# Threshold search for expert choice with one expert's scores per partition and running values in PSUM

### What is the reference?

```python
scores = jax.nn.softmax(xf @ gate_w.T, axis=-1)      # (2368, 8)
vals, idx = jax.lax.top_k(scores.T, k)               # k = 2368 // 8 = 296
y = xf[flat_idx].reshape(k, n, d)
...
h = jax.nn.gelu(jnp.einsum('knd,nfd->knf', y, fc1s) + b1s, approximate=True)
out = (jnp.einsum('knf,ndf->knd', h, fc2s) + b2s) * kept_w[..., None]
xf = xf.at[flat_idx].add(out.reshape(k * n, d))
```

### What was edited?

The masked scores are transposed by TensorE to 88 partitions (8 experts x 11 pairs of tiles) x 222 scores. The rounds are still 15, now written out instead of looped: seven on the high 16 bits and eight on the low 16 bits, both as exact floats. A round counts with three one-scalar operations that compare and accumulate, one for each candidate, TensorE sums over the 11 partitions of an expert with a block mask, one operation turns the three sums into a digit, and one makes the next three candidates. The running value and the value ahead are kept in PSUM and updated during TensorE's sum. At the end the thresholds are spread over the partitions by a matmul and put together as integers. The masks are made by GpSimd, ahead of the power table; the eight bias transposes now come ahead of the rounds, and the weight transposes behind the sum of their round instead of ahead of it.

```diff
--- before.py
+++ after.py
@@ -880,20 +880,36 @@
     LAST = CAP - (NST - 1) * P
     rows_in = [P] * (NST - 1) + [LAST]
     FAR = 4095.0
-    ROUNDS = 15
+    HIGH_ROUNDS, LOW_ROUNDS = 7, 8
+    ROUNDS = HIGH_ROUNDS + LOW_ROUNDS
     NCAND = 3
+    LPE = NT // 2
+    LANES = NE * LPE
+    UNIT = 2.0 ** -16
+    weight_of = lambda i: float(4 ** (HIGH_ROUNDS - 1 - i)) if i < HIGH_ROUNDS else UNIT * 4 ** (ROUNDS - 1 - i)
 
 
     valid = sb("valid", [R, NT])
     valid1 = sb("valid1", [R, NT])
     sc = sb("sc", [R, NE, NT])
+    masked = sb("masked", [R, 2, NE, LPE])
+    bits = [sb(f"bits{v}", [LANES, GT], I32) for v in ("high", "low")]
+    part = [sb(f"part{v}", [LANES, GT]) for v in ("high", "low")]
+    ranked = sb("ranked", [LANES, GT])
+    over = [sb(f"over{k}", [LANES, GT], BF16) for k in range(NCAND)]
+    cnt = sb("cnt", [LANES, NCAND], BF16)
+    step_no = sb("step_no", [LANES, NCAND])
+    cand = [sb(f"cand{i}", [LANES, NCAND]) for i in range(2)]
+    passed = sb("passed", [LANES, NCAND])
+    digit = sb("digit", [LANES, 1])
+    same_a = sb("same_a", [LANES, NE, LPE])
+    same_b = sb("same_b", [LANES, NE, LPE])
+    same = sb("same", [LANES, NE, LPE], BF16)
+    ones_l = sb("ones_l", [LANES, R])
+    lone = sb("lone", [LANES, NE])
+    spoken = sb("spoken", [LANES, NE, 2])
+    told_i = sb("told_i", [R, NE, 2], I32)
     cur = sb("cur", [R, NE])
-    bits = sb("bits", [R, NCAND, NE], I32)
-    cand = sb("cand", [R, NCAND, NE])
-    over = sb("over", [R, NCAND * NE, NT], BF16)
-    cnt = sb("cnt", [R, NCAND * NE], BF16)
-    kept = sb("kept", [R, NCAND, NE])
-    most = sb("most", [R, NE])
     ones_b = sb("ones_b", [R, P], BF16)
     tri = sb("tri", [R, R], BF16)
     sel = sb("sel", [R, 2, NE, NT], BF16)
@@ -942,10 +958,13 @@
     pH = [ps(f"c_h{i}") for i in range(2)]
     pO = [ps(f"c_o{i}") for i in range(2)]
 
+    ahead = pY[0][0:LANES, 0:NCAND]
+    sofar = pY[0][0:LANES, NCAND:NCAND + 2]
+
     made, link = sem("made"), sem("link")
-    counted, reduced, summed, kept_made, most_made, cur_made, bits_made, cand_made = (
-        sem(n) for n in ("counted", "reduced", "summed", "kept_made", "most_made",
-                         "cur_made", "bits_made", "cand_made"))
+    sc_masked, turned, counted, summed, digit_made, cand_made, spoken_made, told_done = (
+        sem(n) for n in ("sc_masked", "turned", "counted", "summed", "digit_made", "cand_made",
+                         "spoken_made", "told_done"))
     routed = sem("routed")
     prefix_done, marks_made, hot_made, ids_done, tile_rows_made, to_gather_made, to_scatter_made = (
         sem(n) for n in ("prefix_done", "marks_made", "hot_made", "ids_done", "tile_rows_made", "to_gather_made",
@@ -1030,7 +1049,20 @@
             nc.gpsimd.iota(tile_no[:, :, :], pattern=[[0, NE], [1, NT]], base=0, channel_multiplier=0,
                            allow_small_or_imprecise_dtypes=True)
             nc.gpsimd.iota(row_no[:, :], pattern=[[0, 1]], base=0, channel_multiplier=1,
-                           allow_small_or_imprecise_dtypes=True).then_inc(made, 1)
+                           allow_small_or_imprecise_dtypes=True)
+            nc.gpsimd.iota(step_no[:, :], pattern=[[1, NCAND]], base=1, channel_multiplier=0,
+                           allow_small_or_imprecise_dtypes=True)
+            nc.gpsimd.memset(same_a[:, :, :], 1.0)
+            nc.gpsimd.memset(ones_l[:, :], 1.0).then_inc(made, 1)
+            pool.wait_ge(made, 2)
+
+            nc.gpsimd.affine_select(out=same_b[:, :, :], in_=same_a[:, :, :], compare_op=ALU.is_ge, fill=0.0, base=0,
+                                    pattern=[[-LPE, NE], [0, LPE]], channel_multiplier=1)
+            nc.gpsimd.affine_select(out=lone[:, :], in_=ones_l[:, 0:NE], compare_op=ALU.is_equal, fill=0.0, base=0,
+                                    pattern=[[-LPE, NE]], channel_multiplier=1).then_inc(made, 1)
+            pool.wait_ge(made, 3)
+            nc.gpsimd.affine_select(out=same[:, :, :], in_=same_b[:, :, :], compare_op=ALU.is_gt, fill=0.0, base=LPE,
+                                    pattern=[[LPE, NE], [0, LPE]], channel_multiplier=-1).then_inc(made, 1)
 
             def gather(e, par):
                 wait_alone(pool, const, to_gather_made, e + 1)
@@ -1102,22 +1134,28 @@
 
             def search_round(i):
 
-                pe.wait_ge(reduced, i + 1)
-                nc.tensor.matmul(pH[0][0:R, 0:NCAND * NE], ones_b[:, 0:R], cnt[:, :],
+                pe.wait_ge(counted, i + 1)
+                nc.tensor.matmul(pH[0][0:LANES, 0:NCAND], same[:, :, :].rearrange("p e t -> p (e t)"), cnt[:, :],
                                  start=True, stop=True).then_inc(summed, 1)
 
-            pe.wait_ge(made, 2)
-
-            with pe.Fori(0, ROUNDS - NF) as i:
-                search_round(i)
+            pe.wait_ge(sc_masked, 1)
+            for half in range(2):
+                mm = nc.tensor.transpose(pH[1][0:LANES, half * R:(half + 1) * R],
+                                         masked[:, half, :, :].rearrange("p e t -> p (e t)"), const.ident[0:R, 0:R])
+            mm.then_inc(turned, 1)
+            pe.wait_ge(made, 4)
             pe.wait_ge(b1_here, 16)
             for j in range(NF):
                 mm = nc.tensor.transpose(pO[0][:, j * NE:(j + 1) * NE], b1_rows[:, j * P:(j + 1) * P],
                                          const.ident[0:NE, 0:NE])
             mm.then_inc(b1_done, 1)
-            for n in range(NF):
-                weight_transposes(0, 0, 0, n)
-                search_round(ROUNDS - NF + n)
+            for i in range(ROUNDS):
+                search_round(i)
+                if i >= ROUNDS - NF:
+                    weight_transposes(0, 0, 0, i - (ROUNDS - NF))
+            pe.wait_ge(spoken_made, 1)
+            nc.tensor.matmul(pH[0][0:R, 0:2 * NE], ones_l[:, :], spoken[:, :, :].rearrange("p e v -> p (e v)"),
+                             start=True, stop=True).then_inc(told_done, 1)
             pe.wait_ge(routed, 2)
             nc.tensor.matmul(pH[0][0:R, 0:2 * NE * NT], tri[:, :], sel[:, :, :, :].rearrange("p a e t -> p (a e t)"),
                              start=True, stop=True)
@@ -1150,7 +1188,7 @@
                     mm.then_inc(yt_done, 1)
 
             row_transposes(0, 0, 0)
-            pe.wait_ge(made, 3)
+            pe.wait_ge(made, 5)
 
             def step(pe, e, half, par):
                 def next_weights(n):
@@ -1245,43 +1283,72 @@
                 dve.wait_ge(link, links[0])
 
             dve.wait_ge(made, 2)
-            nc.vector.memset(cur[:, :], 0.0).then_inc(cur_made, 1)
+            by_half = lambda a: a.rearrange("p (h t) -> p h t", h=2).unsqueeze(2).broadcast_to([R, 2, NE, LPE])
+            nc.vector.tensor_tensor(masked[:, :, :, :], scores[0:R, :, :].rearrange("p (h t) e -> p h e t", h=2),
+                                    by_half(valid[:, :]), ALU.mult).then_inc(sc_masked, 1)
+            nc.vector.memset(sofar, 0.0)
+            nc.vector.memset(reset[:, :], 1.0)
             for k in range(NCAND):
-                last = nc.vector.memset(bits[:, k, :], (k + 1) << 2 * (ROUNDS - 1))
-            last.then_inc(bits_made, 1)
-            nc.vector.memset(reset[:, :], 1.0)
+                nc.vector.memset(cand[0][:, k:k + 1], (k + 1) * weight_of(0))
             chained(nc.vector.tensor_scalar(valid1[:, :], valid[:, :], -1.0, None, ALU.add))
             nc.vector.memset(reset[:, :].rearrange("p (n t) -> p n t", t=NT)[:, :, 0:1], 0.0)
-            chained(nc.vector.tensor_tensor(sc[:, :, :], scores[0:R, :, :].rearrange("p t e -> p e t"),
-                                            every(valid[:, :], NE), ALU.mult))
-            chained(nc.vector.tensor_tensor(sc[:, :, :], sc[:, :, :], every(valid1[:, :], NE), ALU.add))
-            cur_i = cur[:, :].bitcast(I32)
-            flat_cand = cand[:, :, :].rearrange("p c e -> p (c e)")
-            with dve.Fori(0, ROUNDS) as i:
-                dve.wait_ge(cur_made, i + 1)
-                dve.wait_ge(bits_made, i + 1)
-                nc.vector.tensor_tensor(cand[:, :, :].bitcast(I32), every(cur_i, NCAND), bits[:, :, :],
-                                        ALU.bitwise_or).then_inc(cand_made, 1)
-                dve.wait_ge(cand_made, i + 1)
-                nc.vector.tensor_tensor(over[:, :, :].rearrange("p (c e) t -> p c e t", c=NCAND),
-                                        sc[:, :, :].unsqueeze(1).broadcast_to([R, NCAND, NE, NT]),
-                                        cand[:, :, :].unsqueeze(3).broadcast_to([R, NCAND, NE, NT]),
-                                        ALU.is_ge).then_inc(counted, 1)
-                dve.wait_ge(counted, i + 1)
-                with nc.allow_low_precision("counts up to NT are exact in bfloat16"):
-                    nc.vector.tensor_reduce(cnt[:, :], over[:, :, :], AX_X, ALU.add).then_inc(reduced, 1)
-                nc.vector.tensor_scalar(bits[:, :, :], bits[:, :, :], 2, None,
```

(66 more changed lines are left out.)

### What does the profiler show before the change?

The page is one execution under the profiler, slowest core; times in us unless marked ns, Lnnn a source line. Parts: engine busy times, 40 slices in busy tenths (PEclk is TensorE's granted clock), DMA queues, the critical chain, the costliest instruction groups (busy, mean ns, idle before and its releaser), DMA issues. The chain is left out here.

```text
span 1131.4 us, 18922 instructions
## 1 busy us (share of the span) xinstructions
PE 870.7 (77%) x5752; PEld 718.1 (63%) x5753; DVE 694.3 (61%) x1951; ACT 309.8 (27%) x783; POOL 405.4 (36%) x434
## 2 busy tenths in 40 slices
PE   3789999999999750439999983899997606999970
PEld 2778888888888640239999882777885404555440
DVE  3468888878888635868867741555553295444434
ACT  3233333333333200314435421333331100222210
POOL 1013332323323228347323421333443042556640
PEclk9889999999999865559999995899998756999995
DMA  5100111111000006012334314000000050222229
GB/s 173 54 24 9 41 33 41 40 40 39 13 12 18 9 19 227 30 68 95 109 102 139 88 13 99 9 13 11 16 17 17 19 157 29 81 77 81 81 62 256
DMA packets 48348, 69.66 MB, mean 62 GB/s; under 512 B 6785, under 2 KB 40019, under 8 KB 48293
## 3 DMA queue, kind: packets, MB, share of 16 engines
q1 hardware_dynamic: 39190, 50.07, 14.5%
q0 software_dynamic: 8192, 16.47, 5.6%
q10 hardware_dynamic: 910, 2.43, 0.9%
HBM read 50.75 MB, written 18.20 MB: 61 GB/s over the span
## 5 line engine op out<-in xcount | busy, mean ns | idle before, releaser
L2137 PE MATMUL t_g<-t_w_gu,t_xT 128*128 x176 | 68.5, 512 | 6.4 <-issue 3.8
L640 POOL TENSOR_SCALAR ve<-mv 111x2 f32<-111x2 f32 x33 | 7.2, 218 | 157.2 <-DVE mv L689 155.6
L2086 POOL DMA_INDIRECT pair_rows<-t_ow,t_tok_out x44 | 43.4, 987 | 49.2 <-DVE t_tok_in L2281 21.6
L2167 ACT ACTIVATE t_sg<-t_g 128x192 f32<-128x192 f32 x44 | 14.5, 330 | 158.5 <-PE t_g L2137 158.5
L1039 POOL DMA_INDIRECT yg<-y_rows,to_gather x24 | 24.6, 1027 | 90.4 <-issue 75.3
L387 PE MATMUL a_o<-PT,Vbd 74*128 74x296 f32 x132 | 50.1, 463 | 8.3 <-DVE OT_low L746 7.6
L653 POOL TENSOR_TENSOR shared<-shared,sinv 111x444 f32<-111x444 f32 x33 | 30.8, 947 | 69.4 <-DVE sinv L736 69.4
L2080 POOL DMA_INDIRECT t_xg<-x_rows,t_tok_in x44 | 42.8, 972 | 32.6 <-DVE t_tok_in L2281 20.4
L1217 ACT ACTIVATE h_whole<-c_h,b1T 128x296 f32<-128x296 f32 x64 | 32.2, 504 | 73.5 <-PE c_h L2341 73.3
L744 DVE CAST OT_high<-a_o 128x296 fp32r<-128x296 f32 x66 | 30.5, 462 | 34.9 <-PE a_o L387 34.9
L1063 POOL DMA_INDIRECT acc_rows<-ow,to_scatter x24 | 38.0, 1581 | 28.5 <-DVE ow L1385 21.7
(11 more groups left out here) (375 smaller groups left out, 2668.0 us busy)
## 6 DMA issues: line engine op xcount, KB each, us to landing
fc_rows<-in_L_ffn_fc1s_dram SPq DMA_DIRECT2D x8, 1024.0 KB
fc_rows<-in_L_ffn_fc2s_dram SPq DMA_DIRECT2D x8, 1024.0 KB
x_in<-in_x_dram SPq DMA_DIRECT2D x10, 648.0 KB
y_rows<-shared SPq DMA_DIRECT2D x11, 198.0 KB, 2.1
acc_rows<-shared SPq DMA_DIRECT2D x11, 192.0 KB, 2.1
x_rows<-r_x SPq DMA_DIRECT2D x11, 192.0 KB, 2.1
t_picks<-pair_rows SPq DMA_DIRECT2D x5, 384.0 KB, 9.1
t_picks<-pair_rows ACTq DMA_DIRECT2D x5, 384.0 KB, 9.6
```

The costliest lines, as they stand in the source:

```text
L2086: nc.gpsimd.indirect_dma_start(out=pair_rows[:, :], out_offset=bass.IndirectOffsetOnAxis(ap=tok_out[par][:, 0:1], axis=0), in_=ow[par][:, ...
L2137: mm = nc.tensor.matmul(pG[par][:, 0:2 * F], xT[par][:, k, :], w_gu[:, bass.ds(e, 1), k, :], start=(k == 0), stop=(k == 1))
```

### What were the times without the change?

| what | us |
|---|---|
| median of 3 runs | 1133.41 |
| lowest and highest | 1133.3, 1136.91 |
| the profiled execution | 1133.21 |
| its span | 1131.4 |
| PE (TensorE matmul) busy | 870.7 (77%) |
| DVE (VectorE) busy | 694.3 (61%) |
| ACT (ScalarE) busy | 309.8 (27%) |
| POOL (GpSimd) busy | 405.4 (36%) |

### Faster or slower?

The changed kernel takes 1122.1 us (median of 4 runs, 1121.26 to 1122.48), the kernel before 1133.36 us beside it: a ratio of 0.99, 95% interval 0.9876 to 0.9924, 11.3 us less.

What follows compares the result with a forecast made beforehand. The serial search was taken as the bound, its last rounds held by GpSimd's power table and the weight-bank ring. Last keep 15.7 us earlier, less 1.3 tail and 0.5 stalls, left 14 us: 1119.5 us, range 1113.5 to 1125.

Steps and rivals of the forecast that it cites:

- a hold by GpSimd: Last eight search rounds: the power table keeps GpSimd until 453.4 us, delaying weight transposes; without it about 1114 us.
- the case that stalls stretch the last rounds to 2.6 us: Last search rounds: stalls beside GpSimd lengthen them to 2.6 us, giving a time of about 1123 us.
- The search is a serial chain, and what it saves moves everything behind it: Search before the experts: vector sweep, TensorE sum and vector steps run serially; experts start from its result.
- A round is about 1.6 us: Search rounds: about 1.6 us each instead of 3.04; fifteen would save 21 us, new ends give back 3.
- The transposes of the third weight bank wait for GpSimd's first subtraction: First expert's weights, in TensorE's queue: GpSimd is free at 453.4 us, so the third transposes start at 454.7.
- a ring of banks: Last search rounds: weight bank pairs pass through TensorE, ScalarE and GpSimd at 3.75 us each; last keep at 463.6.
- The last keep comes 15.7 us earlier: End of the search rounds: the last keep at 463.6 us instead of 479.32, 15.7 less.
- The longer tail costs 1.3 us: Search after the last keep: its longer tail gives back 1.3 us of the saving.
- stalls 0.5: Search: VectorE operations stalled beside GpSimd, such as the shift that took 0.95 us, cost about 0.5 us.
- It ends slower if each sweep with its count takes 1.1 us: Search rounds: stalled counting sweeps of about 1.1 us would give 1151 us; chance of slower 0.03.

### Why was the prediction right in its time and wrong in what holds up the rounds?

**The main cause.** The kernel got 11.3 us faster, 1133.36 to 1122.1 us, mostly because the chain of small dependent VectorE steps in each of 15 rounds got shorter, by two steps and the loop's hand-over; shorter sweeps and the end of the waits beside GpSimd gave the rest. From the first to the last keep (the first operation behind TensorE's sum) the rounds take 28.28 us instead of 42.51, 14.23 less. The two traces give its parts, for 14 rounds:

| part | us |
|---|---|
| steps behind the sum, 1.08 to 0.39 us a round (the loop's 0.23 among them) | 9.7 |
| sweeps and sum, 1.81 to 1.59 us a round | 3.1 |
| stalls beside GpSimd: 42.51 - 14 x 2.89, now none | 2.1 |
| the step from the high to the low half, 449.42 to 451.96 us instead of one round of 1.98 | -0.6 |
| sum | 14.3 |

Two more steps of 0.19 us in 13 rounds of the changed kernel made the search 4.94 us longer (the median rose by 3.9 us): what such a step costs was shown by this run, with no slack beside it. Of the steps' part the loop alone was shown on the kernel before: its rounds written out went from 2.89 to 2.66 us, and the search from 50.22 to 47.77 us. That the sweeps are the smaller part is read from the two traces; no run had the new sweeps with the old steps.

**How far the time was luck.** The forecast was 14 us less, in a range from 8 to 20; it was 11.3. Two errors of opposite sign met in it: the rounds were taken 0.38 us too short, 5.3 us in 14 rounds, and a hold by GpSimd that didn't come about was priced at 5.5 us (1119.5 against about 1114 us without it). The forecast also gave 1123 us for the case that stalls stretch the last rounds to 2.6 us. The measured 1122.1 us lies near that, but nothing was stretched: each of the last seven keeps came 1.98 us behind the one before.

**The search is a serial chain, and what it saves moves everything behind it.** Right. The first expert's first activation moved from 503.7 to 492.4 us, its stage's last one from 665.8 to 654.5, and the span's end by 10.7 us.

**A round is about 1.6 us.** Wrong: 1.98. A counting sweep over 222 elements took 0.44 us, three from start to end of the last accumulator read 1.18 us (443.87 to 445.05), where 0.8 was forecast. The forecast read the rate from a one-scalar operation without accumulation (176 elements in 0.25 us), and for that form it was about right: one over 222 elements took 0.27 us in the changed kernel. The run with 111 elements a sweep gives the rate of the accumulating form: its third sweep starts 0.50 us behind the first, in the changed kernel 0.73 (443.87 to 444.60). That is 0.23 us for 222 elements, or 1.04 ns each. Sweeps and sum were forecast at 1.15 us and took 1.59; keep and next candidates were forecast at 0.44 us and took 0.39. The Trainium skill gives VectorE 0.96 GHz ("VectorE: DVE Perf Modes", Specifications); one element a cycle would by this estimate take 1.04 ns, and the measured slope agrees.

**The transposes of the third weight bank wait for GpSimd's first subtraction, which the power table holds up until 453.4 us, and from there a ring of banks takes 3.75 us for two rounds.** Wrong for this kernel, and the step that failed. The table did end at 452.63 us, 23.2 us behind the stage's start, but TensorE's transposes of the first bank were only then done, at 452.79 us: GpSimd sat idle 1.50 us ahead of its first subtraction and 0.6 to 0.7 us ahead of each later one, and no sum waited for it. Nor did the ring bind, since two rounds take 3.96 us, and a pair of banks passed in 3.64 us in the runs with shorter rounds. With sweeps of half the length, and so rounds of 1.63 us, the hold did bind: TensorE was idle 1.69 us ahead of the third transposes, and the last keep came 3.3 us earlier instead of 5.2, at 33.1 us behind the stage's start, where the forecast had it (463.6 - 430.38 = 33.2). With the power table left out too the search was 1.29 us shorter still. The mechanism is real and the condition for it, rounds near 1.6 us, wasn't met.

**The last keep comes 15.7 us earlier.** Too much. Against the start of the stage it came 12.6 us earlier (48.94 to 36.36 us behind the first fill). With rounds of 1.98 us VectorE's chain alone sets it.

**The longer tail costs 1.3 us, stalls 0.5.** Too little. From the last keep to the prefix matmul it was 1.28 us and became 3.55, 2.27 more. Of these 1.1 us are one stall: the second selection lay beside GpSimd's last subtraction and took 1.42 us. In a run with mask and threshold in PSUM it took 0.33 us and the tail 2.46 us. The first keep, too, comes later, 8.08 instead of 6.43 us behind the stage's start; an operation over 22 elements beside GpSimd's fills took 2.03 us there, and 1.12 in the kernel before. The whole search shrank by 14.23 - 1.65 - 2.27 = 10.3 us, where 14 had been forecast.

**It ends slower if each sweep with its count takes 1.1 us, as one stalled beside GpSimd would.** It didn't happen: all 45 sweeps took 0.43 or 0.44 us, beside a 1.26 us subtraction as well. The Trainium skill has this in "SBUF — State Buffer", section "Who interferes with whom": the one-scalar form that also writes out its accumulator doesn't use the ports shared with GpSimd, and an operation with two SBUF inputs contends with a GpSimd operation that reads SBUF. Beside the subtractions the traces agree with both: with the running values in SBUF the step that makes the candidates took 1.27 us beside one, with them in PSUM 0.15, and the search 44.99 against 39.91 us. Beside the power table, an operation of GpSimd with two inputs in SBUF too, the second doesn't hold: an addition of two SBUF tensors took 0.34 us there, and as much in a run that left the table out. PSUM is worth 5.1 us of the search in the new layout, which the forecast didn't name. It keeps a loss away more than it gives a gain: in the kernel before such stalls cost 2.1 us.

**What stays open.** The search explains 10.3 of the 11.3 us between the medians. In the profiled executions the first stage also ended 0.9 us earlier and the rest took 0.5 us longer; both change from execution to execution with no edit near them (over all the traces here the first fill came at 429.46 to 433.29 us, and from the prefix matmul to the end it was 647.2 to 652.4), and no cause was looked for.

### What carries over to other kernels?

In a chain of rounds over small data count the dependent steps first: here each cost 0.19 to 0.22 us for anything from 1 to 24 elements, and taking out two of them a round, with the loop's hand-over, paid three times what the shorter sweeps did. Take the rate of an operation from a row with the same form (with or without accumulation), and where two chains share a queue work out which is the slower at the round length that you forecast and at one a quarter longer. Where GpSimd's own operations lie beside a chain of small VectorE steps, try an operand of these steps in PSUM, and look at the two ends of a stage for one operation that takes four or more times its usual time.

### What did the runs show of the hardware that was not expected?

An operation of VectorE over 3 to 22 elements took up to 2.03 us with all its operands in SBUF while GpSimd worked, and 0.15 to 0.17 us with one in PSUM. When the one at the start had its result in PSUM, the next one with all operands in SBUF stalled instead (a cast, 1.37 us instead of 0.27), until GpSimd's row of fills was nearly over. The 18.1 us power operation of GpSimd stalled nothing: in the kernel before a shift of 24 elements took 0.17 us beside it and 0.95 beside a 1.27 us subtraction, and in the changed kernel an addition of two SBUF tensors over 176 elements took 0.34 us beside it.

The granted clock of the retention stage (700 to 850 us) was 0.97 before, 0.96 after and 1.00 with the running values in SBUF or with mask and threshold in PSUM, though the code of that stage is the same in all; why wasn't looked for. With the running values in SBUF the search was 5.1 us longer and the rest 4.1 us shorter. A difference of a few us in an early stage is read from that stage, not from the whole time.
